# Forward column transforms as two 64-row column tiles instead of four 32-row tiles

## The chip, the cores and the metric

The program runs on one core of a Trainium2 chip. The core has a matrix engine (TensorE, PE in the profile; its weight loads are shown apart as PEld), a vector engine (DVE), a scalar engine (ACT), a general engine (POOL) and a sync engine that here only issues DMAs (SP). The metric is the device time of one execution in microseconds. Three runs of the kernel before took 2105.25, 2100.68 and 2105.03 us, median 2105.03. All matrix products are float32.

## The reference, cut to what matters

The input is `x` of shape (8, 32, 128, 128): 8 samples, 32 channels, images of 128x128. Layer 0 is a spectral convolution on a group-normalised input, with a residual. Layer 1 is a Fourier-operator attention block, whose parts that touch the change are these:

```
x1 = x + conv0(gn(x))
xa = gn(x1).reshape(B*T, 1, H, W)
X  = rfft2(xn)                         # spectrum of every image: keys, queries, values, P
...                                    # attention over 32 channels, 32 heads
a  = inorm(p + xa);  an = inorm(a)
m  = gelu(inorm(spectral_conv(an, m0cw)) + m0sw*an)
m  = spectral_conv(m, m1cw) -> inorm, + m1sw*m     # needs rfft2(m), 64 x 33 modes
out = x1 + inorm(m) + a
```

A two-dimensional transform is done as two matrix products: first along the rows of the image (`forward_rows`), then along its columns (`forward_cols`). Only 64 vertical frequencies, real and imaginary part each (128 rows of the result), and 33 horizontal ones (66 columns: real and imaginary) are needed.

## The kernel before, in words

The work is a chain of stages, each a `Block` in which the five engines run their own instruction streams and meet through semaphores. Every stage walks over the 32 channels; one step holds the 8 images (one per sample) of a channel, 128 partitions by 1024 columns. The order on each engine is the order in which the code is written: there is no scheduler. Loops (`Fori`) hold two channels per pass, buffer `u` = 0 or 1; the first and the last channel pair stand partly outside the loop.

`forward_cols` (L935 to L946) is used in two stages.

The **first** is the stage from L959, here called the spectrum stage. POOL makes the group-normalised input with two passes over 128x1024 (L990 multiplies, L995 adds). PE transforms rows (`forward_rows`, L931, with the constant `f1` moving), ACT and DVE copy the result out of PSUM into `rf` (tile `s_rowft`, L955 to L957: a plain copy and a copy turned by 90 degrees), PE transforms columns (L944), ACT and DVE copy the spectra to `spec_u` and `spec_v` (L1018, L1019). ACT squares the input (L1032), DVE sums the squares (L1058), ACT stores the input with a DMA (L1025). A buffer `g[u]` may be written again once its rows are transformed, its squares taken and its store has landed.

The **second** is the stage from L1850, here called the m stage. Per channel PE does an inverse transform by rows (L1654 and L1655: two products per image, whose results are partitions 0 to 63 and 64 to 127 of a bank), the forward rows of the channel before (L931), the inverse columns (L1664), and the forward columns of the channel before (L944). In between, ACT copies the half-done inverse (L1672), DVE adds the inverse result to the scaled input (`layer_input`, L2073, one instruction for each of two halves), ACT applies the gelu (L2008, two halves) and then squares (L2022), DVE sums the squares (L2097), and DVE and POOL multiply the new spectrum by its weights and form energies (L2082 to L2084, L1925, L1929, L2092, L2104, L2105). The two copies of `rf` are shared: DVE half 0, ACT half 1. A DVE instruction waits until everything ahead of it in the code of DVE is done.

In `forward_cols` the stationary operand of a product is a slice of `rf`, the moving operand is the constant `ga` or `gb` with 66 columns. For each of 4 images of a half (`k`) and each of two accumulated parts (`ga`, `gb`) four products of 32 stationary columns each are issued, placed at column tiles 0, 32, 64, 96 of the array. A channel has 2 halves x 4 images x 2 parts x 4 tiles = 64 products. The trace shows each float32 product as two weight loads and two matmuls, so 128 of each.

Of the kernel before, what the change touches and what calls it, by code (L numbers as in the profile page):

```python
# [11 lines left out]
B, T, N = 8, 32, 128  # L12
# [166 lines left out]
def now(s, i, u, by=1):  # L179

    return at(s, u), (by * (i + 1) if isinstance(s, list) else by * (2 * i + u + 1)) + begins(s)


def prev(s, i, u, by=1):

    assert begins(s) > 0 or (u and not isinstance(s, list))
    return (s[1 - u], by * (i + u) + begins(s)) if isinstance(s, list) else (s, by * (2 * i + u) + begins(s))
# [13 lines left out]
def build(nc, x, w_all, consts, cat, weights, wat, out):  # L201
# [48 lines left out]
    with whole:  # L250
# [4 lines left out]
        def K(name, lo=0, hi=P):  # L255
            a, n = cat[name]
            return cst[lo:hi, a:a + n]
# [42 lines left out]
        with ExitStack() as st:  # L300
            def sb(name, cols):
                return st.enter_context(nc.sbuf_tensor(name, [P, cols], F32))
# [117 lines left out]
        with ExitStack() as st:  # L420
# [6 lines left out]
            rf = [t[:, :].rearrange("w (e a b r) -> w b a e r", e=2, a=4, b=2) for t in rowft]  # L427
# [507 lines left out]
        def forward_cols(pe, i, u, h, rf, row_sb, col_ps, col_free):  # L935

            pe.wait_ge(*now(row_sb[h], i, u))
            pe.wait_ge(*prev(col_free[h], i, u))
            for k in range(4):
                o = ps[4 + h][:, k * 2 * MF:(k + 1) * 2 * MF]  # L940
                for part, name in ((0, "ga"), (1, "gb")):
                    for q in range(4):
                        rows = slice(32 * q, 32 * q + 32)
                        last = nc.tensor.matmul(o[rows, :], rf[:, 4 * h + k, part * N + 32 * q:part * N + 32 * q + 32], K(name),  # L944
                                                start=(part == 0), stop=(part == 1), tile_position=(0, 32 * q))
            last.then_inc(col_ps[h][u], 1)  # L946

        def copy_rows(eng, copy, scale, i, u, h, rf, row_ps, row_sb, col_ps):
# [10 lines left out]
        with ExitStack() as st:  # L959
# [5 lines left out]
            rf = [sb(f"s4_rowft{u}", CH * 2 * N)[:, :].rearrange("w (n r) -> w n r", n=CH) for u in range(2)]  # L965
# [6 lines left out]
            with nc.Block() as block:  # L972
# [24 lines left out]
                @block.tensor  # L997
                def _(pe):
                    def rows(i, u):
                        pe.wait_ge(*now(g_ready, i, u))  # L1000
                        for h in range(2):
                            forward_rows(pe, i, u, h, g[u], row_ps, row_sb)

                    def turn(i, last):
                        for u in range(2):
                            if not (last and u):
                                rows(i + u, 1 - u)
                            for h in range(2):
                                forward_cols(pe, i, u, h, rf[u], row_sb, col_ps, col_sb)
                    rows(0, 0)  # L1010
                    with pe.Fori(0, NT - 1) as i:
                        turn(i, False)
                    turn(NT - 1, True)
# [836 lines left out]
        with ExitStack() as st:  # L1850
# [8 lines left out]
            rf = [sb(f"rowft{u}", CH * 2 * N)[:, :].rearrange("w (n r) -> w n r", n=CH) for u in range(2)]  # L1859
# [21 lines left out]
            with nc.Block() as block:  # L1881
# [60 lines left out]
                def _(pe):  # L1942
# [26 lines left out]
                    def cols(i, u):  # L1969
                        for h in range(2):  # L1970
                            forward_cols(pe, i, u, h, rf[u], row_sb, col_ps, spec_done)
# [369 lines left out]
```

## Time and profile before

| what | value |
|---|---|
| median of 3 runs | 2105.03 us (2100.68 to 2105.25) |
| the profiled execution's own time, its span | 2105.33 us, 2103.5 us |
| PE busy | 1663.5 us, 79% of the span |
| PEld busy (beside PE) | 1404.0 us, 67% |
| DVE / ACT / POOL busy | 1319.1 / 1072.3 / 580.6 us |
| L944 matmuls | x8192, 134.4 us busy, 223 ns mean |
| L944 weight loads | x8192, 123.6 us busy, 111 ns mean |
| mean granted TensorE clock | 0.922 |

The span is from the first to the last instruction. Matmuls overlap: the 8192 of L944 last 223 ns each but fill only 134.4 us together, so the cost of one is the distance from its start to the next start, not its own duration. In a row `x128` that merges a run, the last start is the row's start plus its length less one duration. The spectrum stage lies between 657 and 801 us of the span, the m stage between 1615 and 1896 us. The stage after the m stage (inverse transforms with contiguous stationary operands, from 1902 us) serves below for comparison.

### The profile page before, as it was taken

How to read it: one execution, taken by the hardware profiler on the slowest of the kernel's cores; microseconds unless marked ns; L12 is line 12 of the kernel's file. 1: busy time of each engine (PE TensorE's matmuls, PEld its weight loads, DVE VectorE, ACT ScalarE, POOL GpSimd, SP SyncE). 2: the span in 40 equal slices, each digit the busy share in tenths (PEclk: the TensorE clock that was granted, in tenths of full speed). 3: DMA queues.
4: the chain of work that ended last, by engine and by line, in shares of the span. 5: the costliest groups of instructions: out<-in, count | busy, mean ns of one | idle time of the engine just before them, and what ended most of it. 6: DMA issues, size and time to landing. Idle time of an engine off the chain costs nothing. (4 is left out here: it accounts for less than half of the span.)

```text
span 2103.5 us, 103811 instructions
## 1 busy us (share of the span) xinstructions
PE 1663.5 (79%) x43034; PEld 1404.0 (67%) x43034; DVE 1319.1 (63%) x2716; ACT 1072.3 (51%) x2322; POOL 580.6 (28%) x631
## 2 busy tenths in 40 slices
PE   5797365566884997745999999889996999996775
PEld 1697355556883896643666666678784999985675
DVE  3365765564884777984444444454554688875888
ACT  6343466662442666962444444334443555553655
POOL 0265100000004991002444444002010555541110
PEclk9899688888997997986999999999998999997998
DMA  9597799997984882000000000122846543423997
GB/s 392 163 275 215 281 417 417 417 388 265 371 333 131 248 251 105 0 0 2 0 0 0 0 0 0 34 73 88 249 131 169 181 138 121 140 101 150 400 369 298
DMA packets 176551, 384.56 MB, mean 183 GB/s; under 512 B 13920, under 2 KB 100192, under 8 KB 176096
## 3 DMA queue, kind: packets, MB, share of 16 engines
q1 hardware_dynamic: 110944, 274.40, 37.2%
q10 hardware_dynamic: 60928, 92.42, 12.6%
q0 software_dynamic: 4608, 16.78, 2.0%
q8 instruction: 46, 0.75, 0.1%
q14 instruction: 25, 0.20, 0.0%
HBM read 261.52 MB, written 122.03 MB: 182 GB/s over the span
## 5 line engine op out<-in xcount | busy, mean ns | idle before, releaser
L1450 DVE COPY s_hx<-bank 128x512 f32<-128x512 f32 x264 | 170.1, 686 | 203.3 <-PE bank L1398 203.3
L665 PE MATMUL bank<-s_mov,s_w 128*32 128x32 f32 x8320 | 142.1, 240 | 132.5 <-DMA s_w<-in_w 117.6
L1450 ACT COPY s_hx<-bank 128x512 f32<-128x512 f32 x264 | 141.8, 589 | 197.7 <-PE bank L1398 197.7
L665 PEld LDWEIGHTS bank<-s_mov,s_w 128*32 128x32 f32 x8320 | 130.3, 133 | 144.2 <-DMA s_w<-in_w 134.4
L1398 PE MATMUL bank<-s_diag,s_col 32*32 32x256 f32 x8448 | 201.0, 391 | 17.9 <-POOL s_diag L1371 8.1
L1654 PE MATMUL bank<-cst,s_chunk 128*64 128x128 f32 x1536 | 201.2, 288 | 14.5 <-POOL s_chunk L1717 6.4
L1654 PEld LDWEIGHTS bank<-cst,s_chunk 128*64 128x64 f32 x1536 | 187.1, 189 | 24.2 <-issue 7.4
L1655 PE MATMUL bank<-cst,s_chunk 128*64 128x128 f32 x1536 | 201.3, 289 | 0.0
L1655 PEld LDWEIGHTS bank<-cst,s_chunk 128*64 128x64 f32 x1536 | 187.1, 189 | 0.0
L1664 PE MATMUL bank<-cst,s_half 128*128 128x128 f32 x1024 | 133.1, 285 | 42.9 <-ACT s_half L1672 42.9
L1398 PEld LDWEIGHTS bank<-s_diag,s_col 32*32 32x32 f32 x8448 | 112.0, 104 | 75.2 <-issue 50.1
L1664 PEld LDWEIGHTS bank<-cst,s_half 128*128 128x128 f32 x1024 | 124.1, 198 | 50.4 <-ACT s_half L1672 49.8
L1413 PE MATMUL bank<-s_hx,scratch 128*32 128x128 f32 x4224 | 143.5, 277 | 0.5 <-ACT s_flat L1458 0.5
L944 PE MATMUL bank<-cst,s_rowft 128*32 128x66 f32 x8192 | 134.4, 223 | 5.5 <-DVE s_rowft L957 2.8
L944 PEld LDWEIGHTS bank<-cst,s_rowft 128*32 128x32 f32 x8192 | 123.6, 111 | 13.5 <-DVE s_rowft L957 3.0
L1413 PEld LDWEIGHTS bank<-s_hx,scratch 128*32 128x32 f32 x4224 | 107.9, 110 | 36.3 <-issue 28.3
L1363 POOL TENSOR_TENSOR s_col<-spec_u,img_r 128x128 f32<-128x128 f32 x66 | 30.4, 460 | 360.6 <-PE bank L1398 203.6
L1371 POOL TENSOR_TENSOR s_diag<-coef,cst 128x1024 f32<-128x1024 f32 x66 | 127.5, 1932 | 0.0
L1672 ACT COPY s_half<-bank 128x512 f32<-128x512 f32 x128 | 72.0, 587 | 89.1 <-DVE s_res L2321 50.0
L990 POOL TENSOR_TENSOR s_g<-s_x,gn_scale 128x1024 f32<-128x1024 f32 x32 | 64.5, 2015 | 184.4 <-DMA s_x<-x_d 180.3
L1175 ACT ACTIVATE spec_v<-s_low_v,g_i 128x256 f32<-128x256 f32 x256 | 102.5, 493 | 7.9 <-PE bank L1150 4.0
L677 ACT COPY s_mov<-s_raw 64x416 f32<-64x416 f32 x80 | 44.7, 559 | 103.6 <-DMA s_raw<-xs_d 103.5
(376 smaller groups left out, 3876.8 us busy)
## 6 DMA issues: line engine op xcount, KB each, us to landing
s_w<-in_w SPq DMA_DIRECT2D x80, 832.0 KB, 13.4
s_x<-in_x SPq DMA_DIRECT2D x96, 512.0 KB, 5.7
s_y<-y_d SPq DMA_DIRECT2D x48, 512.0 KB, 4.0
s_raw<-xs_d SPq DMA_DIRECT2D x16, 1040.0 KB, 15.6
ds_d<-s_d POOLq DMA_DIRECT2D x32, 512.0 KB, 7.9
s_d<-ds_d SPq DMA_DIRECT2D x32, 512.0 KB, 6.3
x_d<-s_x ACTq DMA_DIRECT2D x32, 512.0 KB, 6.6
s_x<-x_d SPq DMA_DIRECT2D x32, 512.0 KB, 3.7
```

The costliest lines, as they stand in the source:

```text
L665: last = nc.tensor.matmul(ps[g][32 * q:32 * q + 32, 32 * jj:32 * jj + 32], wv[:, j, q, :], mcol[:, q, j, :], start=True, stop=True, tile_p ...
L944: last = nc.tensor.matmul(o[rows, :], rf[:, 4 * h + k, part * N + 32 * q:part * N + 32 * q + 32], K(name), start=(part == 0), stop=(part = ...
L990: nc.gpsimd.tensor_tensor(gv, xin[u][:, :].rearrange("y (m j) -> y m j", j=GRP), gn2_scale[:, :].unsqueeze(2).broadcast_to([P, B * 32, GRP ...
L1175: last = nc.scalar.activation(imag[:, h, j, :], LV3[:, j, :], ACT.Copy, scale=g_i[:, bass.ds(n * HJ + h * JT + j, 1)])
L1371: nc.gpsimd.tensor_tensor(diag[g][:, :].rearrange("p (m k) -> p m k", k=KQ), coef[:, bass.ds(f * 2 * NH, 2 * NH)].unsqueeze(2).broadcast_t ...
L1398: last = nc.tensor.matmul(ps[bank][32 * q:32 * q + 32, 256 * h:256 * h + 256], col[g][rows, c0:c0 + 32], diag[g][rows, 256 * q:256 * q + 256],
L1413: last = nc.tensor.matmul(ps[6][32 * b:32 * b + 32, g * P:(g + 1) * P], probs_t[:, m * 32:(m + 1) * 32], hx[:, m * P:(m + 1) * P], start=( ...
L1450: op(hx5[:, b0:b0 + 2, :, r, :], ps[bank][:, :].rearrange("p (b n c) -> p b n c", b=2, n=8)).then_inc(bank_sb[bank], 1)
L1654: nc.tensor.matmul(bank[0:64, k * N:(k + 1) * N], s, K("inv_re"), start=True, stop=True)
L1655: last = nc.tensor.matmul(bank[64:128, k * N:(k + 1) * N], s, K("inv_im"), start=True, stop=True)
L1664: last = nc.tensor.matmul(bank[:, k * N:(k + 1) * N], half[:, k * N:(k + 1) * N], K("inv_w"), start=True, stop=True)
L1672: nc.scalar.copy(half[:, :], bank[:, :]).then_inc(half_sb[h][u], 1)
```

## The change

Each group of four products of 32 stationary columns becomes two products of 64 stationary columns, at column tiles 0 and 64. The moving operand, the accumulation over `ga` and `gb`, the PSUM banks and the semaphores are the same.

```
-                    for q in range(4):
-                        rows = slice(32 * q, 32 * q + 32)
-                        last = nc.tensor.matmul(o[rows, :], rf[:, 4 * h + k, part * N + 32 * q:part * N + 32 * q + 32], K(name),
-                                                start=(part == 0), stop=(part == 1), tile_position=(0, 32 * q))
+                    for q in range(2):
+                        rows = slice(64 * q, 64 * q + 64)
+                        last = nc.tensor.matmul(o[rows, :], rf[:, 4 * h + k, part * N + 64 * q:part * N + 64 * q + 64], K(name),
+                                                start=(part == 0), stop=(part == 1), tile_position=(0, 64 * q))
```

On PE, the last pass of the spectrum stage's loop and the code behind it (`s_g` is the normalised input, `s_rowft` the row transform, `bank` PSUM; a size such as 32x66 is stationary columns by moving columns):

```order
 L931 MATMUL bank<-cst,s_g 128x128 x8
 L937 REGISTER_ALU
-L944 MATMUL bank<-cst,s_rowft 32x66 x64
+L944 MATMUL bank<-cst,s_rowft 64x66 x32
 L1011 REGISTER_ALU
 L1011 COMPARE_AND_BRANCH
 L931 MATMUL bank<-cst,s_g 128x128 x8
-L944 MATMUL bank<-cst,s_rowft 32x66 x128
+L944 MATMUL bank<-cst,s_rowft 64x66 x64
 L972 UNCONDITIONAL_BRANCH
 L1110 UNCONDITIONAL_BRANCH
```

Nothing moves; 64 products become 32 per channel, and 128 become 64 in the straight code behind the loop.

On PE, the m stage's loop between the inverse columns and the next inverse rows (`s_half` is the half-done inverse, `s_chunk` the spectrum that is transformed back):

```order
 L1664 MATMUL bank<-cst,s_half 128x128 x8
 L937 REGISTER_ALU
-L944 MATMUL bank<-cst,s_rowft 32x66 x64
+L944 MATMUL bank<-cst,s_rowft 64x66 x32
 L1654 MATMUL bank<-cst,s_chunk 64x128
 L1655 MATMUL bank<-cst,s_chunk 64x128
```

Behind L944 the products with 64 stationary columns of L1654 and L1655 follow; before the change the width goes 128, 32, 64 here, after it 128, 64, 64. DVE, ACT, POOL and SP have the same instructions as before.

## Rows read from the trace of the kernel before

**Rows 1.** Busy time by window, m stage: PE, PEld, DVE, ACT, POOL, clock, DMA.
```profile
1700.00:1750.00 50.00, 49.54 (x1191) 47.17 (x1181) 40.04 (x100) 28.96 (x50) 25.86 (x31) 1.00 0.42 135
```

**Rows 2.** Timeline of PE, m stage: start, length, line, tiles, count, idle before.
```profile
1750.58 2.05 PE L931 MATMUL bank<-cst,s_v 128*128 128x128 f32 x16
1752.47 1.95 PE L1664 MATMUL bank<-cst,s_half 128*128 128x128 f32 x16
1754.35 2.07 PE L944 MATMUL bank<-cst,s_rowft 128*32 128x66 f32 x128
1756.35 0.39 PE L1654 MATMUL bank<-cst,s_chunk 128*64 128x128 f32 x1
...
1756.57 0.28 PE L1654 MATMUL bank<-cst,s_chunk 128*64 128x128 f32 x1
...
1758.51 2.05 PE L931 MATMUL bank<-cst,s_v 128*128 128x128 f32 x16
```

**Rows 3.** Timeline of DVE and ACT over the same channel.
```profile
1753.81 1.34 DVE L2073 TENSOR_TENSOR s_v<-bank,s_y 128x512 f32<-128x512 f32 x2
...
1754.52 1.29 ACT L2008 ACTIVATE s_v<-s_v 128x512 f32<-128x512 f32 x2 [0.71 <-DVE s_v L2073]
...
1756.42 1.06 ACT L2022 ACTIVATE s_sq<-s_v 128x1024 f32<-128x1024 f32 x1 [0.61 <-ACT s_v L2008]
...
1757.60 1.22 DVE L2097 TENSOR_REDUCE img_sumsq<-s_sq 128x1024 f32 x1 [0.57 <-ACT s_sq L2022]
...
1761.91 1.27 DVE L2073 TENSOR_TENSOR s_v<-bank,s_y 128x512 f32<-128x512 f32 x2
```

**Rows 4.** Timeline of POOL and PE, spectrum stage.
```profile
706.37 2.02 POOL L990 TENSOR_TENSOR s_g<-s_x,gn_scale 128x1024 f32<-128x1024 f32 x1
...
706.47 2.05 PE L931 MATMUL bank<-cst,s_g 128*128 128x128 f32 x16
...
708.45 2.06 PE L944 MATMUL bank<-cst,s_rowft 128*32 128x66 f32 x128
710.45 2.03 POOL L990 TENSOR_TENSOR s_g<-s_x,gn_scale 128x1024 f32<-128x1024 f32 x1
710.66 0.57 PE L931 MATMUL bank<-cst,s_g 128*128 128x128 f32 x3 [0.15 <-POOL s_g L995]
```

**Rows 5.** Timeline, spectrum stage, its second channel and its end.
```profile
672.69 2.05 PE L944 MATMUL bank<-cst,s_rowft 128*32 128x66 f32 x125
...
676.08 0.31 PE L944 MATMUL bank<-cst,s_rowft 128*32 128x66 f32 x3 [1.34 <-issue]
...
680.23 2.01 POOL L990 TENSOR_TENSOR s_g<-s_x,gn_scale 128x1024 f32<-128x1024 f32 x1 [1.70 <-ACT s_sq L1032]
...
799.88 0.55 PE L944 MATMUL bank<-cst,s_rowft 128*32 128x66 f32 x23 [1.33 <-issue]
800.49 0.38 DVE L1018 COPY spec_u<-bank 128x132 f32<-128x132 f32 x1 [1.88 <-PE bank L944]
```

**Rows 6.** DMA queues, 795 to 800 us, instruction queue: packets, MB, share.
```profile
q8 instruction: 1, 0.02, 1.4%
```

**Rows 7.** L944, m stage: durations in ns, minimum/median/maximum.
```profile
L944 PEld LDWEIGHTS bank<-cst,s_rowft x3968: 106/109/114, 1642.0 to 1884.4; 128*32 128x32 f32 x199
L944 PE MATMUL bank<-cst,s_rowft x3968: 218/221/246, 1642.0 to 1884.4; 128*32 128x66 f32 x199
```

**Rows 8.** Timeline of PE, mixer of layer 0: four tiles, 32 moving columns.
```profile
402.65 1.77 PE L665 MATMUL bank<-s_mov,s_w 128*32 128x32 f32 x104 [1.68 <-DMA s_w<-in_w]
```

**Rows 9.** Busy time of the last channel's L944, m stage: clock 0.55.
```profile
1889.40:1893.20 3.80, 3.68 (x128) 3.46 (x128) 0.56 (x4) 0.00 (x0) 0.00 (x0) 0.55 0.02 4
```

**Rows 10.** Last stage: two-tile products of 64 columns, starts, then weight-load durations.
```profile
1982.42 0.27 PE L1654 MATMUL bank<-cst,s_chunk 128*64 128x128 f32 x1
...
1983.95 0.27 PE L1654 MATMUL bank<-cst,s_chunk 128*64 128x128 f32 x1
...
L1655 PEld LDWEIGHTS bank<-cst,s_chunk x432: 132/137/137, 1940.6 to 2084.2; 128*64 128x64 f32 x144
```

## The prediction, on record before the changed kernel was run

> **What bounds the kernel now.** I started with the table of busy time by engine (PE 79% of the span, so PE is the engine to suspect), then asked where L944 stands: only in two stages. For each I read the timeline of PE beside that of the engines that feed it, looking not at busy shares but at who waits for whom, and last at the distance between starts of matmuls of other shapes, because that says what a product of the new shape will cost.
>
> In the m stage PE is busy 49.54 of 50 us at full clock (1.00) [rows 1], and its runs follow each other without idle time: 1750.58, 1752.47, 1754.35, 1756.35, 1758.51, a channel of 7.93 us [rows 2]. The next one takes 8.12 us, because the loop branches there, so a pair takes 16.05. It looks PE-bound. But there is a second loop in which L944 has no part: DVE adds (L2073, 1753.81), ACT applies gelu (L2008, 1754.52), squares (L2022, 1756.42), DVE sums the squares (L2097, 1757.60), and DVE works through its remaining code until the next L2073 at 1761.91, 8.10 us later [rows 3]. ACT and DVE wait for each other in it, not for PE, with one exception: L2073 is two instructions, and the pair takes 1.27 us in one channel and 1.34 in the next. In the longer one the second half waits for the end of L1664, at 1752.47 + 1.95 = 1754.42 [rows 2, 3], against about 1754.45 when the first half is done. So PE holds back this loop by 0.07 us in two channels and no more. Two loops of nearly equal length run side by side; shortening one leaves the other.
>
> In the spectrum stage POOL does two passes over each channel, 706.37 to 710.45, that is 4.08 us, without a gap, while PE waits 0.15 us for it, one of 12 such waits, mostly in every second channel [rows 4]. PE runs L931 in 1.98 us (706.47 to 708.45) and L944 in about 2.0. POOL bounds this stage, PE stands 0.15 / 2 = 0.075 us per channel behind it. Two stalls break the rhythm, both in front of a matmul of L944, both released by nothing the trace shows ("issue"): 1.34 us at 676.08 and 1.33 us at 799.88 [rows 5]. The first delays the squares and makes POOL wait 1.70 us at 680.23; the second is followed by DVE L1018, the last work of the stage, which waited 1.88 us [rows 5]. The instruction queue moves a packet of 0.02 MB in that window [rows 6]: these look like PE running out of fetched instructions in straight code.
>
> **What one group of products costs.** Before: 128 pairs of weight load and matmul last 2.07 us, less the 0.22 of the last matmul [rows 2, 7], so 1.85 us for 127 distances: 14.6 ns each, 58.3 ns for a group of four tiles. What limits that is told by a run with only 32 moving columns instead of 66: the distance is (1.77 - 0.24) / 103 = 14.9 ns [rows 8], so it isn't the moving operand but a floor per instruction pair (the 0.24 is an estimate, from the 0.22 here). And at a clock of about half, 66 columns take 3.68 us for the run, (3.68 - 0.3) / 127 x 4 = 106 ns a group [rows 9], so the moving operand alone would need 53 to 55 ns at full clock. Floor and stream are nearly equal.
>
> After: half as many pairs, so the floor (29 ns a group) is out of play and three things remain. The stream, 53 to 55 ns. The weight load, whose duration is 109 ns for 32 columns and 137 for 64 [rows 7, 10]: 28 ns per 32 columns, so about 55 ns for 64. And whether the loads of both tiles run at once. Rows 10 show a two-tile stream in the same form, 64 stationary and 128 moving columns, with 14 distances from 1982.42 to 1983.95: 109.3 ns a pair. Scaled by 66/128 that is 56.4 ns. The new pair distance is bounded below by 53 and above by 109.3 (if the loads of the two tiles went in turn, 2 x 55, which rows 10 can't exclude since their stream hides it). I take 57, near the scaled row, because the four-tile run loads 128 columns in 58.3 ns, which in turn would need 4 x 28 = 112. Per channel: 31 x (58.3 - 57) = 0.04 us less on PE. Halving the products gives almost nothing.
>
> The Trainium skill ("TensorE: Matmul & The Clock Gate", section "Wait — 56ns, not 53.3ns?") says that starts never come closer than about 25 ns however few columns move. By that rule the run before would take 128 x 25 = 3.2 us and the run after 1.8 (its stream), a gain of 1.4 us a channel; rows 2 and 7 show 14.6 ns between starts in four column tiles, so the measurement decides and this gain isn't there.
>
> **The change of tile width.** In the m stage the width of the array's tiles goes 128, 32, 64. Around such a change the rows show a loss: L1654 starts 0.15 us after the last start of L944 (1754.35 + 1.85 = 1756.20 to 1756.35) where 0.02 to 0.06 is normal, and its second image comes 0.22 us after the first where 0.12 is normal [rows 2]. That is 0.2 us, and after the change L944 and L1654 have the same width. PE gains 0.2 + 0.04 = 0.24 us a channel, bound below by 0.04 if the loss has another cause. In the spectrum stage L944 stands between full-width products on both sides, so nothing goes there.
>
> **What reaches the end.** m stage: PE gains 0.24 us a channel, but the loop of ACT and DVE lets through only 0.07 per two channels [rows 3]: 15 x 0.07 = 1.0 us. Late next is DVE/ACT, at (16.05 - 0.07) / 2 = 7.99 us a channel. Spectrum stage, steady: 0, hidden behind POOL's 4.08 us; if PE became slower, the cover is 0.075 us a channel. Stalls: PE takes 144 pairs (16 of L931, 128 of L944) in 4.08 us before, 80 after, so it asks for instructions at 0.56 of the rate; both stalls stand in code that is run straight through, and I expect both to go. The first is worth POOL's 1.70 us (its wait, not PE's), since POOL sets the pace from there on; the second its 1.33 us at the end of the stage [rows 5]. From both sides: nothing, if a fetch boundary merely falls elsewhere in the same code, or 3.0 us. A mere shift could also lengthen a stall in the next stage, whose code is straight too; I give that 1 us either way. Nothing waits newly, no DMA and no semaphore moves.
>
> Sum: -1.0 - 1.7 - 1.3 = -4.0 us. The profiled execution took 2105.33 us (span 2103.5 and 1.8 around it), which is 0.3 above the median of 2105.03. Forecast: 2101.3 on its own time, 2101.0 against the median.
>
> **Rivals.**
>
> *The stalls stay* (the boundary falls elsewhere, or they have another cause). For it: the packet of rows 6 doesn't name its engine. Against: both stand at 125 and about 240 pairs into dense code. Then -1.0 us: 2104.
>
> *Two wide tiles have a dearer handover* (slower). Load and stream of a pair are both about 55 ns, while in rows 10 the load (55) has 109 ns to hide in. If swapping the weights can't be hidden any more, the pair distance rises. Above 58.3 + 0.075/0.031 = 60.7 ns PE becomes the bound of the spectrum stage and each ns costs 31 x 31 ns = 0.96 us there; above 58.3 + (0.24 - 0.04)/0.031 = 65 ns also in the m stage. It outweighs the 4.0 us of the forecast from about 64.5 ns. At 70: 9 us + 5 us - 3 = +11: 2116.
>
> *The two loads go in turn*, 109 ns a pair. PE takes 31 x 51 = 1.58 us more a channel: (1.58 - 0.075) x 31 = 47 us in the spectrum stage, (1.58 - 0.2) x 31 = 43 in the m stage, less 3: 2192. Against it stand the four-tile runs (128 columns loaded in 58 ns).
>
> The Trainium skill (same page, section "LDWEIGHTS (loading the stationary operand)") lets a load grow with its columns alone, 64 / 1.2 = 53 ns; that agrees with the 28 ns per 32 columns of rows 7 and 10, and with one load at a time it would give this rival.
>
> *More comes through than the cap*: the m stage's loop shortens by more than 0.07, because DVE's L2082 to L2084, which wait for L944, then never touch its path. At 0.2 us a channel it would be -6 there, 2096. Against: L2097 waits for ACT, 0.57 us after them [rows 3].
>
> **How the numbers follow.** Forecast (2099 to 2103) 0.50; stalls stay (2103 to 2106) 0.22; dearer handover (2106 to 2118) 0.13; loads in turn 0.05; more through 0.10. A measurement of this kernel can tell about 0.3% from no change, 6.3 us: faster is below 2098.7, slower above 2111.3. Faster: all of the last case and a little of the first, 0.12. Slower: loads in turn and half of the handover, 0.12, with 0.01 for the unforeseen, 0.13. Same: 0.75. The range 2096.5 to 2109 leaves out loads in turn, most of the handover beyond 67 ns and the outer edge of "more through".
>
> **What would show it.** L944 x4096, a run of 64 in about 1.8 + 0.2 us (pair distance 55 to 60 ns), weight loads of 137 ns. In the m stage L1654's second image 0.12 us behind its first, PE with gaps of about 0.2 us a channel that end on DVE or ACT, and L2073 always 1.27 us. In the spectrum stage POOL's step still 4.08 us, no "issue" in L944, PE waiting for POOL 0.1 us or more a channel. The prediction is wrong if a pair takes over 64 ns, if POOL's or DVE's step changes, or if the stalls remain.

## The result, and the profile after

The changed kernel takes 2091.26 us in the median of 20 runs (2087.19 to 2103.30), the one before, run beside it, 2104.04 us (20 runs, 2094.88 to 2110.52). The ratio is 0.9944, with a 95% interval from 0.9932 to 0.9956: 12.8 us faster, where 4.0 were forecast, and below the lower end of the range (2096.5). Runs of one kernel scatter by a few tenths of a per cent, more than most single steps here are worth. So below, timed ratios decide whether a version is faster, and the lengths of stages in the profiled executions say where. These lengths run from start to start and are differences of times read to 0.1 us.

| stage, us | before | after | forecast |
|---|---|---|---|
| spectrum stage (first L990 to last L1019) | 142.9 | 137.9 | -3.0 |
| m stage (first L1907 to last L2105) | 266.5 | 260.4 | -1.0 |
| all the rest of the span | 1694.1 | 1691.9 | 0 |
| span | 2103.5 | 2090.2 | |

The rest holds no changed instruction. Its stages vary without a pattern: the one ahead of the m stage took 211.9 us before, 214.6 after, and 208.1 to 215.3 in the kernels below, the last one 165.1 to 177.3. So 11.1 of 13.3 us lie in the two stages that hold L944. The page of after, its line of busy time:

```profile
PE 1658.8 (79%) x38938; PEld 1404.5 (67%) x38938; DVE 1313.5 (63%) x2716; ACT 1067.7 (51%) x2322; POOL 581.4 (28%) x631
```

PE has 4096 matmuls fewer (each product is two in the trace) and is busy 4.7 us less in sum (1663.5 before). None of this is in L944 itself, which fills 135.3 us together where it filled 134.4: halving the products saved nothing in them. The durations of L944 in after (minimum/median/maximum in ns), here over both stages, which answer to [rows 7]:

```profile
L944 PEld LDWEIGHTS bank<-cst,s_rowft x4096: 132/137/231, 666.6 to 1880.6; 128*64 128x64 f32 x196
L944 PE MATMUL bank<-cst,s_rowft x4096: 219/222/374, 666.6 to 1880.6; 128*64 128x66 f32 x196
```

One channel of the m stage on PE (start, length, engine, line, operation, tile, count), as [rows 2]:

```profile
1741.60 2.05 PE L931 MATMUL bank<-cst,s_v 128*128 128x128 f32 x16
...
1745.37 2.10 PE L944 MATMUL bank<-cst,s_rowft 128*64 128x66 f32 x64
1747.29 0.33 PE L1654 MATMUL bank<-cst,s_chunk 128*64 128x128 f32 x1
...
1747.46 0.28 PE L1654 MATMUL bank<-cst,s_chunk 128*64 128x128 f32 x1
...
1749.40 2.05 PE L931 MATMUL bank<-cst,s_v 128*128 128x128 f32 x16
```

The run of L944 lasts 2.10 us (2.07 before): less the last matmul's 0.22 that is 1.88 us for 63 distances, 29.8 ns each and 59.7 ns a pair (58.3 for the four tiles before). L1654 follows 1.92 us behind its start (2.00 before), its second image 0.17 us behind the first (0.22). A channel takes 1749.40 - 1741.60 = 7.80 us (7.93), the one in which the loop branches 7.84 (8.12). Over a window, as [rows 1], PE is busy in all of the 50 us (49.54 before):

```profile
1700.00:1750.00 50.00, 50.00 (x825) 48.44 (x820) 39.85 (x103) 29.05 (x52) 26.59 (x33) 1.00 0.42 140
```

So the saving of PE came through whole. DVE and POOL over that channel, in after:

```profile
1741.99 1.92 POOL L1917 TENSOR_TENSOR s_y<-s_y,y_scale 128x1024 f32<-128x1024 f32 x1
...
1743.45 0.49 DVE L2105 COPY cross<-s_prod 128x8 f32 x1
1743.85 0.68 DVE L955 COPY s_rowft<-bank 128x512 f32<-128x512 f32 x1
...
1745.11 1.27 DVE L2073 TENSOR_TENSOR s_v<-bank,s_y 128x512 f32<-128x512 f32 x2
```

and the same in the kernel before, where the prediction did not look, with its last channel, in which POOL has no L1917:

```profile
1758.79 1.92 POOL L1917 TENSOR_TENSOR s_y<-s_y,y_scale 128x1024 f32<-128x1024 f32 x1
...
1759.96 0.78 DVE L2105 COPY cross<-s_prod 128x8 f32 x1
1760.65 0.68 DVE L955 COPY s_rowft<-bank 128x512 f32<-128x512 f32 x1
...
1896.15 0.17 DVE L2105 COPY cross<-s_prod 128x8 f32<-128x8 f32 x1
```

L2105 copies 8 elements per partition. Alone it takes 0.17 us; beside POOL's L1917 it starts at 1759.96 and ends at 1760.74, when L1917 ends (1760.71). In after it is 0.49 us and ends at 1743.94, with L1917 at 1743.91. Its length is a wait, and how long it is depends on when POOL began.

In the spectrum stage POOL's step is 4.08 us as before. Neither stall of [rows 5] is left: POOL goes on without a gap, and L1018 waits 0.32 us where it waited 1.88. The second channel and the end of the stage, in after:

```profile
670.62 2.10 PE L944 MATMUL bank<-cst,s_rowft 128*64 128x66 f32 x64
...
676.82 2.02 POOL L990 TENSOR_TENSOR s_g<-s_x,gn_scale 128x1024 f32<-128x1024 f32 x1
...
793.66 0.38 DVE L1018 COPY spec_u<-bank 128x132 f32<-128x132 f32 x1 [0.32 <-PE bank L944]
```

### The profile page after: what moved, and what is told of

It is laid out like the page before. It is cut to its first block and busy times, and to the rows that moved or that the text cites. A ratio compares the mean times of both kernels' runs of the same rounds, so it can differ in the third digit from the quotient of the medians.

```text
span 2090.2 us, 95619 instructions
## 1 busy us (share of the span) xinstructions
PE 1658.8 (79%) x38938; PEld 1404.5 (67%) x38938; DVE 1313.5 (63%) x2716; ACT 1067.7 (51%) x2322; POOL 581.4 (28%) x631
## 5 line engine op out<-in xcount | busy, mean ns | idle before, releaser
L1654 PE MATMUL bank<-cst,s_chunk 128*64 128x128 f32 x1536 | 203.7, 291 | 12.9 <-POOL s_chunk L1717 6.4
L1655 PE MATMUL bank<-cst,s_chunk 128*64 128x128 f32 x1536 | 203.6, 291 | 0.0
L1654 PEld LDWEIGHTS bank<-cst,s_chunk 128*64 128x64 f32 x1536 | 190.6, 190 | 19.0 <-POOL s_chunk L1717 7.1
L1655 PEld LDWEIGHTS bank<-cst,s_chunk 128*64 128x64 f32 x1536 | 190.5, 190 | 0.0
L1664 PE MATMUL bank<-cst,s_half 128*128 128x128 f32 x1024 | 130.1, 281 | 43.6 <-ACT s_half L1672 43.6
L1664 PEld LDWEIGHTS bank<-cst,s_half 128*128 128x128 f32 x1024 | 121.2, 194 | 51.2 <-ACT s_half L1672 50.7
L944 PE MATMUL bank<-cst,s_rowft 128*64 128x66 f32 x4096 | 135.3, 224 | 2.9 <-DVE s_rowft L957 2.9
L944 PEld LDWEIGHTS bank<-cst,s_rowft 128*64 128x64 f32 x4096 | 126.5, 138 | 10.6 <-DVE s_rowft L957 3.1
L990 POOL TENSOR_TENSOR s_g<-s_x,gn_scale 128x1024 f32<-128x1024 f32 x32 | 64.5, 2016 | 181.2 <-DMA s_x<-x_d 180.4
## 6 DMA issues: line engine op xcount, KB each, us to landing
s_raw<-xs_d SPq DMA_DIRECT2D x16, 1040.0 KB, 15.3
```

The costliest lines, as they stand in the source:

```text
L990: nc.gpsimd.tensor_tensor(gv, xin[u][:, :].rearrange("y (m j) -> y m j", j=GRP), gn2_scale[:, :].unsqueeze(2).broadcast_to([P, B * 32, GRP ...
L1654: nc.tensor.matmul(bank[0:64, k * N:(k + 1) * N], s, K("inv_re"), start=True, stop=True)
L1655: last = nc.tensor.matmul(bank[64:128, k * N:(k + 1) * N], s, K("inv_im"), start=True, stop=True)
L1664: last = nc.tensor.matmul(bank[:, k * N:(k + 1) * N], half[:, k * N:(k + 1) * N], K("inv_w"), start=True, stop=True)
```

## The experiments

Theory A, formed on these rows: in the m stage ACT and DVE are no loop of their own of nearly the same length. PE's L944 releases DVE's L2083, that POOL's L1925, L1929 and L1917, and L1917's end lets L2105 end, behind which come L955 to L957 and the next L944. PE set the pace, the rest rode along and stretched L2105 with it. PE's own saving is the change of tile width. In the spectrum stage the number of instructions made the stalls. Rivals: the saving comes from halving the products; a loop without PE set the pace, and something in it got shorter; the stalls moved by chance. The steps below are those of two channels of the m stage, read between L2105s 18 channels apart. Where a kernel was timed only once, its time has no interval.

**One stage at a time, and the change once more** (m_only, spec_only, after_again). The helper gets the tile width as an argument; m_only calls it with 32 in the spectrum stage and 64 in the m stage, spec_only the other way round; after_again is the changed kernel.

```diff
+                    for q in range(N // width):
+                        rows = slice(width * q, width * q + width)
```

> Two 64-row tiles in the m stage alone, the spectrum stage keeps four tiles of 32. Theory A (PE still sets the pace of the m stage; the chain of ACT and DVE is no loop of its own, since its copy L2105 ends only with POOL's L1917, which follows L944): the step falls from 16.05 to about 15.64 us per two channels, 15 x 0.41 = 6 us, time about 0.3% below the kernel before. Theory B (the recorded one: ACT and DVE let through 0.07 us per two channels): 1 us, 0.05%. Both: the two stalls of the spectrum stage are still there.

> Two 64-row tiles in the spectrum stage alone. Theory S (both issue stalls go because PE needs half the instructions, and nothing else changes there): POOL's step stays 4.08 us, 3.0 us less in this stage. If the trace of the changed kernel is typical, a further wait of POOL for a DMA (1.6 us) and 2.5 us of the next stage go too, 6 to 7 us, 0.3%. Rival: the stalls have another cause and stay, 0 us. The m stage keeps 16.05 us per two channels.

> The changed kernel once more beside the others. Stage lengths as in its trace: spectrum 137.9, m stage 260.4 us. 10 to 13 us less than the kernel before, ratio 0.994.

| | ratio to before, 95% | spectrum | m | step, two channels |
|---|---|---|---|---|
| before | 1 | 142.9 | 266.5 | 16.05 |
| m_only | 0.9979 (0.9956 to 1.0003) | 141.3 | 261.4 | 15.64 |
| spec_only | 1.0001 (0.9981 to 1.0022) | 138.1 | 265.4 | 16.05 |
| after_again | 0.9946 (0.9927 to 0.9964) | 138.2 | 260.2 | 15.64 |

In the traces the change splits: each half shortens its own stage, about as much as the whole change does. The spectrum stage scatters, though, m_only's being 1.6 us below that of before with the same code. Over all kernels it takes 141.3 to 144.7 us with four tiles (4 traces) and 137.8 to 138.7 with two (12 traces). The timed ratios don't add up so well: neither half alone is faster beyond its interval, the halves make 0.998 together, the whole 0.9945, a difference of some 7 us with an uncertainty of about the same size. Whether that is scatter stays open.

**Change of tile width, without fewer products** (inv32). The kernel before, but with the inverse products behind L944 in four 32-wide tiles too, so that they have L944's width; PE gets 32 matmuls more a channel. The code shown is shortened.

```diff
-                            inverse_rows(pe, i, u, h, lambda n: ch3[u][:, :, n], ...)
+                                for q, name in enumerate(("inv_re", "inv_re", "inv_im", "inv_im")):
+                                    f0 = 32 * (q % 2)
+                                    last = nc.tensor.matmul(ps[6 + h][32 * q:32 * q + 32, k * N:(k + 1) * N],
+                                                            ch3[u][:, f0:f0 + 32, 4 * h + k], K(name), ...)
```

> The kernel before (columns in four tiles of 32), but the inverse rows of the m stage also in four tiles of 32, so that L944 and the product behind it have the same width, with more instructions and not fewer. Theory W (the change of tile width costs 0.2 us): the first products behind L944 follow at the normal distance, and PE gains 0.15 to 0.2 us per channel there; the strided loads are half as wide as well, which may take the distance of an image from 122 to about 108 ns, another 0.2 us; the m stage becomes 6 to 12 us shorter if PE sets its pace (A), 1 us under B. Rival F (the gain comes from fewer instruction pairs): no gain at the border, the time the same or longer, since 32 products per channel are added.

The ratio is 0.9997 (0.9976 to 1.0018), so no gain is shown in the time, but the m stage takes 262.8 us, 3.7 less (6 to 12 were expected), and the step is 15.70. A channel without the branch and one with it on PE, and DVE's copy in the latter:

```profile
1749.91 2.05 PE L931 MATMUL bank<-cst,s_v 128*128 128x128 f32 x16
1751.80 1.95 PE L1664 MATMUL bank<-cst,s_half 128*128 128x128 f32 x16
1753.67 2.07 PE L944 MATMUL bank<-cst,s_rowft 128*32 128x66 f32 x128
1755.56 0.72 PE L1962 MATMUL bank<-cst,s_chunk 128*32 128x128 f32 x17
...
1757.42 2.05 PE L931 MATMUL bank<-cst,s_v 128*128 128x128 f32 x16
1759.31 1.95 PE L1664 MATMUL bank<-cst,s_half 128*128 128x128 f32 x16
1761.39 2.07 PE L944 MATMUL bank<-cst,s_rowft 128*32 128x66 f32 x128
1763.59 2.11 PE L1962 MATMUL bank<-cst,s_chunk 128*32 128x128 f32 x64
...
1760.93 0.41 DVE L957 COPY s_rowft<-bank 128x256 f32<-128x256 f32 x1
```

The first inverse product now starts 1.89 us behind L944 instead of 2.00, and the channel takes 7.51 us. A shorter wait at the border without halving a product speaks against the rival "fewer products". But the whole gain of this run is no measure of the width: the inverse products have narrower loads too, and their own run to the next L931 lasts 1.86 us (1755.56 to 1757.42) where it lasts 2.16 before, 0.30 us less, of which only about 0.1 lies at the border (the 0.22 us between the first two images). The narrower strided loads were expected to give about 0.2 us, which fits the rest. The next two runs give the width a price of its own.

The other channel, with the branch, takes 15.70 - 7.51 = 8.19 us, and two things make it 0.68 us dearer. L944 starts 2.08 us behind L1664 instead of 1.88, 0.05 us after the end of DVE's L957 (1761.34): here the chain through the held copy already holds PE up by 0.2 us. The other 0.48 lies around the branch, where the inverse products start 2.20 us behind L944 and run on more slowly. In after (128 matmuls a channel) the channel with the branch is dearer by 0.04 us, before (192) by 0.19. So what a turn of the loop costs PE is larger in the kernels with more instructions in it; that fetching them is the reason is not shown. Of the change's 0.41 us per two channels 0.15 (0.19 less 0.04) is this, and 0.26 is in the border behind L944, 0.13 in each channel.

**The price of a change of width** (dummy64, dummy32). After, with one more product group per half behind L944, over the same 66 columns, in two 64-wide or in four 32-wide tiles. The first adds stream only, the second also two changes of width. Their results are not used. The lines shown are dummy64's.

```diff
+                        for q in range(2):   # dummy32: range(4), 32 wide
+                            nc.tensor.matmul(ps[3][64 * q:64 * q + 64, 0:66], rf[u][:, 0, 64 * q:64 * q + 64], K("ga"), ...)
```

> The changed kernel with one more pair of products (64 stationary, 66 moving columns, into a bank that nothing reads) between L944 and the inverse rows of the m stage. No change of width. Both theories: 2 x 58 ns on PE per channel (two passes), so the step goes from 15.64 to 15.64 + 2 x 0.12 = 15.88 us per two channels if PE sets the pace; m stage about 264 us.

> The same with one group of four products of 32 stationary columns, which take the same 58 ns per pass but put two changes of width (64 to 32 and back) where there was none. Theory W (0.2 us for a change, about half before and half behind it): the step is 0.2 to 0.4 us per channel longer than with the pair of 64, 16.3 to 16.7 us per two channels, m stage 270 to 277 us. Rival (the width is free): as with the pair of 64, 15.88.

One run each: 2093.56 and 2107.48 us; m stage 262.6 and 270.9, steps 15.88 and 16.43. The steps differ by 0.55 us for four changes of width, 0.14 us each. The trace of dummy32 shows where (L1973 are the added products):

```profile
1748.19 0.32 PE L1973 MATMUL bank<-cst,s_rowft 128*32 128x66 f32 x8
1748.44 0.39 PE L1654 MATMUL bank<-cst,s_chunk 128*64 128x128 f32 x1
...
1748.66 0.28 PE L1654 MATMUL bank<-cst,s_chunk 128*64 128x128 f32 x1
```

The 0.22 us between the first two images of L1654, which stood before and was 0.17 in after, is back. The Trainium skill ("TensorEngine Tiling (Array Packing)", section "Key Properties") says that a change of the tiling mode drains TensorE, without a price. The traces agree that such a change costs time, here 0.14 us.

**Does POOL's work set the pace before?** (no_scale). The kernel before, with L1917 on 8 columns of one image instead of all; this leaves the scaling of y out.

```diff
-                        nc.gpsimd.tensor_tensor(by_image, by_image, per_image(y_scale[:, :], i, u).unsqueeze(2).broadcast_to([P, CH, N]),
+                        nc.gpsimd.tensor_tensor(by_image[:, 0:1, 0:8], by_image[:, 0:1, 0:8], by_image[:, 0:1, 0:8],
```

> The kernel before, with the scaling of y by POOL in the m stage (L1917, 1.9 us a channel) left out but for eight columns. Theory A: L2105 takes its 0.17 us, as in the last two channels, and no longer 0.63 to 0.78, so it was held by POOL; the step stays 16.05 us, since PE sets it. Theory B (ACT and DVE are a loop of their own with PE 0.07 us behind): L2105 is long for its own reasons, and the step stays or falls by at most 0.1.

2098.75 us in one run (before 2103.91 beside it), m stage 266.2 us, step 16.05, unchanged. DVE in it:

```profile
1753.67 0.17 DVE L2105 COPY cross<-s_prod 128x8 f32 x1
1753.85 0.69 DVE L955 COPY s_rowft<-bank 128x512 f32<-128x512 f32 x1
...
1755.40 1.52 DVE L2073 TENSOR_TENSOR s_v<-bank,s_y 128x512 f32<-128x512 f32 x2 [0.20 <-PE bank L1664]
```

L2105 is down to 0.17 us in every channel, where it took 0.62 and 0.78 in turn. What DVE gains it spends waiting for PE's L1664: 0.20 us ahead of L2073 and 0.25 between its two halves (1.52 us instead of 1.27). PE alone set the pace before: the loop that was to let through only 0.07 us has at least 0.45 us of slack in each channel.

**Taking more off PE** (contig, contig_again). In after, the inverse products' stationary operand lies at a stride of 8 floats; here the m stage's chunk is laid out so that it is contiguous.

```diff
-            ch3 = [c[:, :].rearrange("p (f n) -> p f n", n=CH) for c in chunk]
+            ch3 = [c[:, :].rearrange("p (n f) -> p n f", f=64) for c in chunk]
```

> The changed kernel, with the spectrum of the m stage laid out image by image for the inverse rows, so that their stationary operand is contiguous (in the last stage such a pair takes 109 ns, here 122). PE gains 16 x 13 ns = 0.2 us per channel. Theory A: the loop L944, L2083, POOL's L1925, L1929, L1917, DVE's L2105, L955 to L957, L944 has about 0.15 us to spare per channel, so 0.1 to 0.15 us comes through: 15.35 to 15.45 us per two channels, 3 to 4 us less than the changed kernel in the m stage. Theory B: nothing comes through, 15.64.

> contig once more, as partner on the same chip: step of the m stage 15.41 to 15.42 us per two channels, L944 2.01 to 2.05 us behind L1664, ratio to before 0.991 to 0.993.

The ratios are 0.9915 (0.9883 to 0.9947) and 0.9913 (0.9891 to 0.9935); m stage 257.5 and 257.7 us, step 15.42. Images of L1654 follow each other at 109 ns instead of 123. DVE and PE of contig (the window ends inside the run of L1664, so its row shows 5 of 16):

```profile
1752.75 0.45 DVE L2105 COPY cross<-s_prod 128x8 f32 x1
...
1754.04 0.41 DVE L957 COPY s_rowft<-bank 128x256 f32<-128x256 f32 x1
...
1752.46 0.72 PE L1664 MATMUL bank<-cst,s_half 128*128 128x128 f32 x5
...
1754.51 2.10 PE L944 MATMUL bank<-cst,s_rowft 128*64 128x66 f32 x64
```

L944 starts 2.05 us behind L1664 where 1.88 is normal, and 0.06 us after L957's end: here, at 7.71 us a channel, the chain through POOL and the held copy takes over from PE. There is a cap, as the prediction said, but it stands at 7.71 and not at 7.99, and L944 is part of it.

**The same with POOL's work in another order** (contig_pool, contig_both_pool). L1917 behind L1907 and L1911 instead of before them, meant to end it earlier relative to the copy; contig_both_pool also has the contiguous layout in the stage before. (In the loop POOL's order becomes L1925, L1929, L1907, L1911, L1917.)

```diff
                             prepare(i + 1, u)
-                            filtered(i, u)
                             scale_y(i + 1, u)
+                            filtered(i, u)
```

> contig, with POOL scaling y (L1917) ahead of the sums that wait for DVE (L1925, L1929) and no longer behind them, so that L2105 and the copies behind it aren't held by it. Theory A: the loop over L917's work loses its 1.9 us and PE is the bound alone; all of the 0.2 us per channel comes through: 15.2 to 15.3 us per two channels against 15.415 of contig, 2 us less. Rival (L2105 isn't held by POOL in this order of things, or another wait takes over at once): 15.4 or more.

> contig_pool, with the same contiguous layout for the inverse rows of the stage before (L1717), whose pairs take 122 ns too. 64 of its pairs per 128 images... PE spends 2 x 128 pairs x 2 x 13 ns = 3 to 6 us less in the row parts of that stage; 212 to 215 us before. If its copies (ACT and DVE, L1750) set the pace of that part, nothing.

Both are slower: 1.0084 (1.0054 to 1.0113) and 1.0071 (1.0045 to 1.0097), m stage 287.9 us each, 17.8 us per two channels, where 15.2 to 15.3 were expected. My sign was wrong; POOL, DVE and PE of contig_pool say why:

```profile
1753.51 1.91 POOL L1917 TENSOR_TENSOR s_y<-s_y,y_scale 128x1024 f32<-128x1024 f32 x1
...
1753.83 1.62 DVE L2105 COPY cross<-s_prod 128x8 f32 x1
...
1756.76 2.10 PE L944 MATMUL bank<-cst,s_rowft 128*64 128x66 f32 x64 [1.29 <-DVE s_rowft L957]
```

L1917 begins 0.32 us ahead of the copy instead of 1.5 us (1751.25 against 1752.75 in contig), so the copy is held for nearly all of it, and PE waits 1.29 us for L957. A miss as an improvement, but it shows the chain.

**Is it the kind of instruction that POOL holds?** (reduce, contig_reduce, contig_both_reduce). The copy is written as a sum over a single element, same result; alone on after, on contig, and on contig with the contiguous layout in the stage before as well.

```diff
-                        nc.vector.tensor_copy(per_image(cross0[:, :], i, u), pd[:, 1, :, 0])
+                        nc.vector.tensor_reduce(per_image(cross0[:, :], i, u), pd[:, 1, :, 0:1], AX.X, ALU.add)
```

> The changed kernel with only the copy L2105 replaced by a sum over a single element. Theory A: L2105 0.17 to 0.25 us instead of 0.49 and 0.58; PE has no wait in the m stage of the changed kernel, so the step stays at 15.64 us per two channels. Theory B: L2105 stays at 0.5 us or L955 grows by as much; the step stays too.

> The changed kernel with the contiguous chunk of the m stage (as in contig) and with DVE's copy L2105 replaced by a sum over a single element. In contig the first L944 of a channel starts 2.01 to 2.05 us behind the first L1664 where 1.88 us is normal, 0.06 us after L957 ends, and L957 follows L2105, which ends with POOL's L1917. Theory A (POOL holds the copy because it is a copy within SBUF): L2105 takes about 0.17 to 0.25 us, L955 to L957 come 0.2 us earlier, PE alone sets the pace, 15.1 to 15.2 us per two channels instead of 15.415, the m stage about 4 us shorter than in contig, near 2085 in all. Theory B (POOL holds whatever DVE runs beside L1917): L2105 or L955 stays long, the step stays at 15.4, the time that of contig.

> As contig_reduce, and the chunk of the stage before the m stage laid out contiguously too. Weight loads of the inverse products there were seen at a stride of 8 elements as well; if PE bounds that stage, its 30 channels give up to 0.2 us each, 6 us; if ACT, DVE or a DMA bound it, 0 to 1 us. Theory A: 2079 to 2085; theory B of contig_reduce: 4 us more.

| | time, us | ratio to before, 95% | step | m stage |
|---|---|---|---|---|
| reduce | 2088.72, one run | | 15.64 | 258.9 |
| contig_reduce | 2082.90 | 0.9896 (0.9879 to 0.9914) | 15.12 | 252.0 |
| contig_both_reduce | 2077.05 | 0.9875 (0.9849 to 0.9900) | 15.12 | 252.0 |

DVE, POOL and PE of contig_reduce:

```profile
1751.34 1.91 POOL L1917 TENSOR_TENSOR s_y<-s_y,y_scale 128x1024 f32<-128x1024 f32 x1
...
1752.51 0.16 DVE L2105 TENSOR_REDUCE cross<-s_prod 128x8 f32 x1
1752.58 0.68 DVE L955 COPY s_rowft<-bank 128x512 f32<-128x512 f32 x1
...
1753.84 1.38 DVE L2073 TENSOR_TENSOR s_v<-bank,s_y 128x512 f32<-128x512 f32 x2
...
1752.55 0.72 PE L1664 MATMUL bank<-cst,s_half 128*128 128x128 f32 x5
...
1754.43 2.10 PE L944 MATMUL bank<-cst,s_rowft 128*64 128x66 f32 x64
```

L2105 takes 0.16 us in the middle of L1917, L955, a copy whose source is a bank, runs beside it unhindered, and L944 is back at 1.88 us behind L1664. Only the copy from SBUF to SBUF was held. By itself that gives the step nothing (reduce: 15.64, PE-bound); with a faster PE it gives 0.30 us per two channels, 5.5 us of the m stage. The Trainium skill ("SBUF — State Buffer", section "Who interferes with whom") says that a copy on VectorE can take the port pair that it shares with GpSimd, that whichever of the two comes second is then blocked for the whole instruction of the other, and that a reduction on trn2 never contends. The traces agree: in every kernel that keeps copy and scaling, all copies that start while L1917 runs end about 0.03 us behind it, except one in contig_pool that starts 0.01 us behind its start and takes 0.17; the sum takes 0.16 us beside it. Reading that rule beside the varying length of L2105 would have found the slack. contig_both_reduce is the fastest kernel of the case; the stage before the m stage took 210.6 us in its profile, 214.0 in contig_reduce, which is within that stage's scatter, so only 0.9875 against 1 is shown, not that it beats contig_reduce. Nor does the time alone show that contig_reduce beats contig, whose interval overlaps its own (0.9896 and 0.9913, timed side by side); the 5.5 us are those of the traces.

**The stalls: count or place?** (half_parts). The kernel before, with the second part ("gb") of each product left out in the spectrum stage: same four 32-wide tiles, half as many products.

```diff
-                for part, name in ((0, "ga"), (1, "gb")):
+                for part, name in ((0, "ga"), (1, "gb"))[:parts]:   # parts = 1 in the spectrum stage
```

> The kernel before, four tiles of 32, with the second accumulated part (gb) left out in the spectrum stage: as many products there as in the changed kernel, at the old width. Theory S (the stalls come from the number of instructions in straight code): no issue gap in front of L944 in this stage, stage length at most 138.5 us, as with two tiles (137.9 to 138.7), where four tiles take 141.3 to 144.7. Rival (the narrow tiles or something else in them stall): the gaps of 1.3 to 2.2 us at the second channel and at the end are still there.

2092.82 us in one run (before 2097.43 beside it), spectrum stage 136.9, m stage 266.5 as before. No idle time of PE in that stage ends on "issue". The kernels with the full number of products in four tiles all have both stalls, at the same two places with other lengths: 1.34 and 1.33 us before [rows 5], 1.51 and 0.75 in inv32, and in m_only (timeline of PE):

```profile
675.69 0.31 PE L944 MATMUL bank<-cst,s_rowft 128*32 128x66 f32 x3 [1.25 <-issue]
...
798.03 0.55 PE L944 MATMUL bank<-cst,s_rowft 128*32 128x66 f32 x23 [0.82 <-issue]
```

and in no_scale:

```profile
675.94 0.31 PE L944 MATMUL bank<-cst,s_rowft 128*32 128x66 f32 x3 [2.16 <-issue]
...
800.72 0.55 PE L944 MATMUL bank<-cst,s_rowft 128*32 128x66 f32 x23 [1.79 <-issue]
```

With half the products, whether by wider tiles or by leaving a part out, none has them. So it is the number of instructions in the same time that made the stalls, and not the narrow tiles. That it is the fetching that lags is argued from "issue" and from the packets of the instruction queue (42 over the span of after, 46 over that of before), not shown.

**Going on to one tile** (one_tile). Width 128 in both stages.

> One product of 128 stationary columns in place of two of 64, in both stages, a quarter of the instructions of before. Theory L (the weight load of 128 columns, 107 ns, can't hide behind 66 moving columns, 55 ns): 112 ns per product, 3.6 us per channel where the runs before take 1.85, so 1.65 us a channel in the spectrum stage and 1.75 in the m stage, about 105 us slower, 5%. Rival F (the number of instruction pairs is what counts): no slower than the changed kernel, 2091 us.

Ratio 1.0384 (1.0354 to 1.0414), 82 us slower where about 105 were expected; spectrum stage 178.8, m stage 313.6 us. In the m stage:

```profile
1751.36 3.69 PE L944 MATMUL bank<-cst,s_rowft 128*128 128x66 f32 x32
```

and its weight load, all of them:

```profile
L944 PEld LDWEIGHTS bank<-cst,s_rowft x2048: 186/192/333, 669.3 to 1973.1; 128*128 128x128 f32 x187
```

A matmul starts every 110 ns, (3.69 - 0.28) / 31, instead of a pair every 59.7. As I read it, a load of 128 columns hides behind a stream of 66 only in part, while the loads of two or four tiles run side by side; the rows show the distances, not the reason.

## Why the prediction was wrong

**What one group of products costs**: near, with the wrong sign. Taken were 57 ns a pair, 59.7 came, so L944 costs 0.03 us a channel more and not 0.04 less; the loads took 137 ns as taken. "Halving the products gives almost nothing" holds in the stream itself. The rivals of the dearer handover and of loads in turn did not come; one_tile's 110 ns is about what the second would have cost.

**The change of tile width**: right in place, and near in size partly by luck. Taken were 0.24 us a channel on PE with the pair distance; PE's channel fell by (16.05 - 15.64) / 2 = 0.20. Of that 0.13 is the border behind L944 (0.14 us a change by the dummies): L1654 starts 0.08 us earlier behind L944, and its second image comes 0.17 us behind its first, down from 0.22, where 0.12 was foreseen. The other 0.07 is the turn of the loop, which the prediction did not name.

**What reaches the end, m stage**: this step failed. It read a second loop of ACT and DVE "in which L944 has no part" and let 0.07 us per two channels through. The loop was closed by taking every instruction from L2097 to the next L2073 for work, and one of them, L2105, held 0.45 to 0.6 us of waiting for POOL, which waited for PE's L944 through L2083. So L944 had a part in that loop after all, and PE could get down to 7.71 us a channel (contig) before it held. Through came 0.41 us per two channels; over 15 such pairs 6.1 us instead of 1.0. no_scale shows the slack (L2105 0.17 us, DVE waits for PE, step the same), contig_reduce a DVE that runs at 7.56 us a channel where the prediction put its floor at 7.99. The forecast gaps of PE on DVE or ACT did not come; PE was busy in all of the window. The sign that could have been read beforehand stands above: the same copy at 0.78 us and, in the last channel, at 0.17. The rival "more comes through" had the size (6 us) and a reason near the right one, and got a chance of 0.10.

**The stalls**: right, both went, and half_parts shows that the count was the cause. The stage gained 5.0 us where 1.70 + 1.33 = 3.0 were counted. PE's waits for POOL of 0.1 us or more a channel, foreseen for the spectrum stage, did not come: the trace of after has 3 in that stage, that of before 13, and in the steady part of after PE begins a channel's L931 within 0.1 us of POOL's next L990 (701.38 against 701.29). A wait of POOL of 1.6 us for a DMA that stood before is missing after too; it comes and goes with lengths of up to 0.9 us in the other kernels, with four tiles and with two, so I take it for scatter.

**The sum**: 3.0 + 1.0 were forecast, 5.0 + 6.1 came in the two stages, and about 2 us elsewhere, which no instruction of the change explains. The largest part of the miss, 5.1 us, is the m stage's.

## What to carry to other kernels

When two loops seem to run side by side at the same pace, compare each instruction's length with the same one where its neighbours are idle (the first or last turn): a length that varies can be a wait in disguise, and then that loop is not the bound. Give neighbouring products of TensorE the same tile width, and a contiguous stationary operand; narrow tiles pay only as far as a load would not hide behind its stream. Keep small SBUF-to-SBUF copies of VectorE away from long GpSimd instructions, or write them in a form that GpSimd doesn't hold.

## What the runs showed of the hardware

- A change of the tile width between products cost PE 0.14 us (dummy32 against dummy64, four changes in 0.55 us).
- Weight loads of 32, 64 and 128 columns in fp32 took 109, 137 and 192 ns (before, after, one_tile). With a stride of 8 floats the 64 columns of L1654 took about 214 instead of 137, and its products followed at 123 instead of 109 ns (after, contig).
- Four column tiles started matmuls every 14.6 ns. In the straight code of the spectrum stage this rate ended in stalls of 0.75 to 2.2 us (before, m_only, inv32, no_scale). A turn of the m stage's loop cost 0.04, 0.19 and about 0.48 us with 128, 192 and 224 matmuls a channel (after, before, inv32); in dummy32, with 136, it cost nothing that shows.
- A VectorE copy of 8 elements within SBUF took 0.17 us alone and 0.40 to 1.92 beside GpSimd's L1917 (contig, contig_both_pool), ending with it; the sum over one element took 0.16 beside the same instruction.
